# Attention loop of a fused layer: next step's scores, maximum and exponentials issued ahead of this step's transposes

### What is the reference?

```python
# x: (1, 8192, 4096)
x = layernorm(x + attn(x))
x = layernorm(x + ffn(x))          # per-head ffn on permuted channels

def attn(x):
    q, k, v = split(conv1d(x, conv_w) + conv_b, 3)     # 3 taps, 4096 -> 3 * 1024
    # in blocks of 128 tokens, 16 heads of 64:
    qh, kh, vh = q @ wq + bq, k @ wk + bk, v @ wv + bv
    scores = where(causal, qh * scale @ kh.T, -1e9)    # 128 x 128 per block and head
    p = softmax(scores, axis=-1)
    return ((p @ vh) @ wo + bo) @ proj_w + proj_b
```

### What does the change do?

The probabilities get two buffers. TensorE issues the scores of step it+1 before it waits for the probabilities of step it; VectorE takes the maximum of step it+1 after the multiplication of step it and before the copy of the transposes; ScalarE makes the exponentials of step it+1 before it moves the output of step it. Eight `tensor_scalar` become one `tensor_mul` with a broadcast operand, and the copy of the transposes is made on 32-bit words.

```diff
-        self.p = bf(SC2, 0, 8, 128)
+        self.p = bf(AR, 48128, 2, 8, 128)
@@ TensorE
-    for it in range(16):
+    def scores(it):
...
         mm.then_inc(S['pe_sc'], 1)
+
+    t.wait_ge(S['act_qkv'], 48)
+    t.wait_ge(S['dve_khz'], 2)
+    scores(0)
+    for it in range(16):
+        b, hg, pr = it // 2, it % 2, it % 2
+        if it < 15:
+            scores(it + 1)
         t.wait_ge(S['dve_p'], it + 1)
         if it >= 2:
             t.wait_ge(S['dve_pt'], it - 1)
         for hl in range(8):
             mm = t.transpose(M.ptbank[pr][:, hl * 128:(hl + 1) * 128],
-                             M.p[:, hl, :], M.c_ident[:, :])
+                             M.p[:, pr, hl, :], M.c_ident[:, :])
@@ VectorE
+    def row_max(it):
+        v.wait_ge(S['pe_sc'], it + 1)
+        v.reduce_max(M.nmx[:, it % 2:it % 2 + 1], M.scores(it % 2), axis=AX.X,
+                     negate=True).then_inc(S['dve_red'], 1)
+
+    row_max(0)
     for it in range(16):
         pr = it % 2
-        v.wait_ge(S['pe_sc'], it + 1)
-        v.reduce_max(M.nmx[:, pr:pr + 1], M.scores(pr), axis=AX.X,
-                     negate=True).then_inc(S['dve_red'], 1)
         v.wait_ge(S['act_exp'], it + 1)
-        v.reduce_sum(M.ssum8, M.p, axis=AX.X).then_inc(S['dve_soft'], 1)
+        if it:
+            v.wait_ge(S['dve_p'], it)
+        v.reduce_sum(M.ssum8, M.p[:, pr, :, :], axis=AX.X).then_inc(S['dve_soft'], 1)
         v.wait_ge(S['dve_soft'], 2 * it + 1)
         v.reciprocal(M.rec8, M.ssum8).then_inc(S['dve_soft'], 1)
         v.wait_ge(S['dve_soft'], 2 * it + 2)
-        for hl in range(8):
-            op = v.tensor_scalar(M.p[:, hl, :], M.p[:, hl, :],
-                                 M.rec8[:, hl:hl + 1], None, ALU.mult)
-        op.then_inc(S['dve_p'], 1)
+        v.tensor_mul(M.p[:, pr, :, :], M.p[:, pr, :, :],
+                     M.rec8.unsqueeze(2).broadcast_to([128, 8, 128])).then_inc(S['dve_p'], 1)
+        if it < 15:
+            row_max(it + 1)
         v.wait_ge(S['pe_tp'], it + 1)
         if it >= 2:
             v.wait_ge(S['pe_o'], it - 1)
-        v.tensor_copy(M.pT2[:, pr, :], M.ptbank[pr]).then_inc(S['dve_pt'], 1)
+        v.tensor_copy(M.pT2[:, pr, :].bitcast(I32),
+                      M.ptbank[pr].bitcast(I32)).then_inc(S['dve_pt'], 1)
@@ ScalarE
+    def exp(it):
+        s.wait_ge(S['dve_red'], it + 1)
+        if it >= 2:
+            s.wait_ge(S['pe_tp'], it - 1)
+        s.activation(M.p[:, it % 2, :, :].rearrange("p a b -> p (a b)"), M.scores(it % 2),
+                     AF.Exp, bias=M.nmx[:, it % 2:it % 2 + 1]).then_inc(S['act_exp'], 1)
+
+    exp(0)
     for it in range(16):
         b, hg, pr = it // 2, it % 2, it % 2
-        s.wait_ge(S['dve_red'], it + 1)
-        if it >= 1:
-            s.wait_ge(S['pe_tp'], it)
-        s.activation(pf, M.scores(pr), AF.Exp,
-                     bias=M.nmx[:, pr:pr + 1]).then_inc(S['act_exp'], 1)
+        if it < 15:
+            exp(it + 1)
         s.wait_ge(S['pe_o'], it + 1)
```

More of the change, by code:

```diff
@@ L245, in tensor_prog @@
         mm.then_inc(S['pe_qkv'], 1)
-    for it in range(16):
+    def scores(it):
         b, hg, pr = it // 2, it % 2, it % 2
         sc8 = M.scores(pr).rearrange("p (j n) -> p j n", j=8)
-        if it == 0:
-            t.wait_ge(S['act_qkv'], 48)
-            t.wait_ge(S['dve_khz'], 2)
         if it >= 2:
@@ L628, in scalar_prog @@
         op.then_inc(S['act_qkv'], 1)
-    pf = M.p.rearrange("p a b -> p (a b)")
+    def exp(it):
[5 more added lines that the diff above has]
+    exp(0)
     for it in range(16):
         b, hg, pr = it // 2, it % 2, it % 2
-        s.wait_ge(S['dve_red'], it + 1)
-        if it >= 1:
-            s.wait_ge(S['pe_tp'], it)
-        s.activation(pf, M.scores(pr), AF.Exp,
-                     bias=M.nmx[:, pr:pr + 1]).then_inc(S['act_exp'], 1)
+        if it < 15:
+            exp(it + 1)
         s.wait_ge(S['pe_o'], it + 1)
```

### Where does the old version spend its time?

How to read it: one execution, slowest core, us unless ns; L and a number is a source line. 1 busy time by engine, 2 the same in 40 slices (tenths; PEclk the granted TensorE clock), 3 DMA queues, 4 the chain that set the end, 5 groups by cost and what they waited for, 6 DMA issues and landing times.

```text
span 1561.1 us, 18519 instructions; the slowest of 8 cores (1531.6 to 1561.1 us)
## 1 busy us (share of the span) xinstructions
PE 1250.7 (80%) x5968; PEld 553.4 (35%) x5968; DVE 881.8 (56%) x1205; ACT 561.8 (36%) x600; POOL 164.3 (11%) x175
## 2 busy tenths in 40 slices
PE   2768999999999999999994332598879899988800
PEld 0223444444444444444442222333323333333300
DVE  5997666766667676665203444213243555576783
ACT  1112333333333333332452111234336676766600
POOL 1000000000000000000000000000300232135363
PEclk9789999999999999999996555698979999999955
DMA  8875777677777767778807900059867993475342
GB/s 261 279 238 182 224 230 233 224 230 230 228 225 228 233 223 233 231 227 214 149 1 110 159 0 1 1 85 287 278 212 192 172 200 119 88 147 151 108 168 102
DMA packets 61935, 277.15 MB, mean 178 GB/s; under 512 B 7104, under 2 KB 7152, under 8 KB 56336
## 3 DMA queue, kind: packets, MB, share of 16 engines
q1 hardware_dynamic: 43264, 201.38, 40.8%
q0 software_dynamic: 18576, 74.59, 22.4%
HBM read 283.28 MB, written 33.55 MB: 203 GB/s over the span
## 4 chain that ended last, share of the span: by engine, by line
PE 70%; DVE 12%; issue 7%; DMA 4%; ACT 4%; POOL 1%; DVEq 1%; ACTq 0%; SPq 0%; POOLq 0%
PE PS L220 41%; PE PS L344 7%; PE PS L244 5%; PE PS L367 5%; PE PS L381 5%; PE PS L299 2%; PE PS L320 2%; ACT AR L682 2%; DVE AR L547 2%; DVE AR L492 1%; DMA y<-AR 1%; DVE AR L484 1%; DVE AR L487 1%; DMA AR<-conv_w 1%; ACT AR L636 1%
## 5 line engine op out<-in xcount | busy, mean ns | idle before, releaser
L220 PE MATMUL PS<-AR 128*128 128x512 bf16 x3072 | 682.7, 386 | 62.5 <-DVE AR L431 57.5
L220 PEld LDWEIGHTS PS<-AR 128*128 128x128 bf16 x3072 | 304.2, 99 | 440.5 <-issue 90.9
L608 ACT ACTIVATE AR<-AR 128x1024 bf16<-128x1024 f32 x192 | 202.9, 1057 | 503.9 <-PE PS L220 491.1
L468 DVE TENSOR_TENSOR AR<-AR 128x512 bf16<-128x512 f32 x192 | 132.9, 692 | 145.2 <-PE PS L220 137.2
L463 DVE TENSOR_TENSOR AR<-AR 128x512 f32<-128x512 f32 x192 | 132.7, 691 | 41.5 <-DVE AR L469 20.3
L682 ACT ACTIVATE AR<-PS 128x1024 bf16<-128x1024 f32 x128 | 124.4, 1022 | 81.3 <-PE PS L367 76.5
L367 PE MATMUL PS<-AR 128*128 128x512 bf16 x512 | 124.2, 382 | 24.4 <-ACT AR L682 18.0
L344 PE MATMUL PS<-AR 128*128 128x512 bf16 x512 | 122.0, 392 | 22.9 <-issue 13.6
L469 DVE TENSOR_TENSOR AR<-AR 128x512 bf16<-128x512 f32 x192 | 131.3, 684 | 0.0
L558 DVE SCALAR_TENSOR_TENSOR AR<-PS,c_projb,AR 128x512 f32<-128x512 f32 x64 | 47.1, 747 | 130.8 <-PE PS L344 86.5
L381 PE MATMUL PS<-AR 128*128 128x512 bf16 x512 | 115.7, 379 | 1.0 <-DVE AR L539 1.0
(11 more groups left out here) (81 smaller groups left out, 928.2 us busy)
## 6 DMA issues: line engine op xcount, KB each, us to landing
AR<-conv_w SPq DMA_DIRECT2D x192, 768.0 KB, 5.9
AR<-ffn POOLq DMA_DIRECT2D x23, 1024.0 KB, 39.6
AR<-xeo SPq DMA_DIRECT2D x16, 1026.0 KB, 9.4
AR<-xT SPq DMA_DIRECT2D x32, 512.0 KB
y<-AR SPq DMA_DIRECT2D x32, 512.0 KB
AR<-proj_w POOLq DMA_DIRECT2D x4, 2048.0 KB, 47.4
AR<-wq POOLq DMA_DIRECT2D x1, 2048.0 KB, 25.3
AR<-wk POOLq DMA_DIRECT2D x1, 2048.0 KB, 20.0
```

The source lines that it names most:

```text
L220: mm = t.matmul(M.bank((c % 2) * 4 + j), M.U[:, i % 2, u, k, :], M.V[:, g * 4 + k, j, :], start=(i % 8 == 0 and k == 0) if c > 1 else (g = ...
L468: v.tensor_add(M.Uf[:, i % 2, 2, :], M.tsum, w[:, 2, :])
L608: s.activation(M.Uf[:, i % 2, 0:2, :], M.wstage[:, i % 3, 0:2, :], AF.Identity).then_inc(S['act_u'], 1)
```

### What were the times without the change?

| | value |
|---|---|
| median of 3 runs | 1553.67 us |
| profiled execution, its own time | 1562.63 us |
| its span (slowest core) | 1561.1 us |
| spans of the eight cores | 1531.6 to 1561.1 us |
| PE busy, share of the span | 1250.7 us, 80% |
| DVE busy | 881.8 us, 56% |
| ACT busy | 561.8 us, 36% |
| first and last start of the loop's maximum | 830.6 and 988.9 us |
| in 910 to 990 us: PE, DVE, ACT busy of 80 us | 27.66, 34.91, 12.59 us |
| in 910 to 990 us: granted TensorE clock, DMA share | 0.50, 0.00 |
| in 1000 to 1040 us: PE busy of 40 us, clock | 38.44 us, 0.92 |

### What did the forecast say?

No engine was the limit, but one chain through all of them, 10.58 us a step, falling to 5.6: 15 steps gain 75 us, so 1553.7 becomes 1479, less one for TensorE's clock, 1478 us, range 1466 to 1492.

### Faster or slower?

The changed kernel takes 1478.2 us (median; 1473.19 to 1481.39, 4 runs), the kernel before 1553.29 us beside it: a ratio of 0.95, 95% interval [0.9436, 0.9565], so 75 us less. The profiled execution took 1481.39 us, with a span of 1479.8 us on the slowest core (1452.5 to 1479.8 us).

The account below looks back on a forecast made before the run.

Parts of the forecast that it names:

- That TensorE, the copy and the value matmuls would leave the circle: Attention loop: transposes, copy, value matmuls and next scores no longer stand between a multiplication and the next maximum.
- That the circle left over would be maximum, exponentials, sum, reciprocal and multiplication: Attention loop after the change: only VectorE with ScalarE still goes round, 5.6 us a step instead of 10.58.
- The sum of 5.6 us a step: New loop step: maximum 1.37, exponentials 1.23, sum 1.22, reciprocal 0.41, hand-overs included, multiplication 1.3, gap about 0.08 us.
- the multiplication with its gap: VectorE in the new step: one multiplication put at 1.3 us, from a 1.22 us row, plus about 0.08 of gap.
- That the copy would hide under the exponentials, ending 0.5 us before them: New loop step: the copy ends at 2.1 us, before the exponentials at 2.6 let the sum begin.
- that the next scores would be ready with 0.6 us to spare: TensorE's side work in the new step: next scores there 4.96 us after the multiplication, inside 5.6, at clock 0.50.
- That VectorE works for about 5.5 us in an old step: Old loop step of 10.58 us: VectorE works for about 5.5 us of it.
- One microsecond for a TensorE that comes out of the loop at full clock: Start of the output stage: full clock regained in a denser loop may give 2 or 3 us; one counted.
- The way to a slower kernel, a broadcast multiplication of 6.3 us: VectorE's broadcast multiplication in the loop: 6.3 us instead of 1.3, kernel 1555 to 1570 us; chance of slower 0.01.

### Why was the prediction right?

The forecast was 1478 us (1466 to 1492), and 1478.2 was measured. Main cause: the order of issue. Before, each of the 16 steps of the attention loop was a circle through all engines, 10.55 us long on average: maximum, exponentials, sum, reciprocal, multiplications, transposes, copy, value matmuls, next scores, next maximum. After, the step is 5.42 us, and only VectorE and ScalarE are in its circle. 15 times the difference is 77 us; the medians differ by 75 us, so the loop accounts for the whole gain, within the scatter.

- *That TensorE, the copy and the value matmuls would leave the circle*: shown. With the new order but the eight multiplications and the 16-bit copy put back, the kernel took 1481.53 us and a step 5.63; with only the scores issued ahead 1511.42 us and 7.81 us a step. So of 77 us, 41 come from the scores ahead, 33 from the earlier maximum and exponentials (no run separates the two), 3 from the one multiplication. With the mask matmuls left out, a step of the kernel before shrank from 10.55 to 9.69 us and one of the changed kernel not at all (5.42 and 5.43).
- *That the circle left over would be maximum, exponentials, sum, reciprocal and multiplication*: shown. The starts in the trace follow in that order with gaps of 0.18 us and less between one's end and the next one's start, and with exponentials over half the columns, 0.42 us shorter, a step lost 0.42 us where nothing else came in and 0.38 on average.
- *The sum of 5.6 us a step*: measured 5.44 in a regular step. The mis-sized term is the multiplication with its gap, put at 1.3 + 0.08 us and measured at 1.15 from its start to the next maximum. It takes 1.23 us, and the maximum, with nothing to wait for, starts 0.08 us before its recorded end where a gap was expected. The hand-over from the exponentials to the sum was 0.18 us, 0.06 more than counted. That is 0.17 us a step, 2 to 3 us in all.
- *That the copy would hide under the exponentials, ending 0.5 us before them, and that the next scores would be ready with 0.6 us to spare*: both hold, with less room. The copy ended 0.26 us before the exponentials. From the end of the multiplication over transposes, copy, value matmuls and scores to the earliest start of the maximum it took 4.95 us (4.84 to the scores' end, and the 0.11 that the maximum of the old loop started behind them), where 4.96 had been added up; the maximum itself started 0.40 us after that, since the step was shorter than counted.
- *That VectorE works for about 5.5 us in an old step*: misread. Its operations in one step of the trace before add up to 4.72 us (1.22, 1.22, 0.20, 1.39 and 0.69). No term of the sum rests on it.
- *One microsecond for a TensorE that comes out of the loop at full clock*: not there. The granted clock was 0.52 to 0.54 on average in the new loop (0.51 before), with PE busy 62% of 870 to 910 us; it was 1.00 for 1.5 us of one step, but 0.50 from 910 us to the loop's end. The output stage began at 0.50 in both kernels: its first matmuls follow each other every 0.43 us, and the clock rose 6 us after its start, before and after.
- *The way to a slower kernel, a broadcast multiplication of 6.3 us*: it took 1.23 us. Put into the old order, the one multiplication and the 32-bit copy together gave a ratio of 0.9967 [0.9933, 1.0], from 0.16 us a step.

The loop brought 2 us more than the sum had (77 and not 75) and the output stage one less; both are within the scatter of the runs (1473 to 1481 us), so the last digit of the forecast is luck, and the step length is what it got right.

### What carries over to other kernels?

Where no engine is busy and a step repeats to the hundredth of a microsecond, write the step down as a circle of starts, and ask which members belong to this iteration's result and which to the next one's input. Everything that only the result needs can be issued behind the next input's work; the new step is the sum of what is left with its hand-overs, provided that the rest fits in as slack, and that must be added up as well (4.95 of 5.4 us here). Fusing operations inside such a circle is worth only their own difference, here 3 of 77 us.

The next limit is near, and it is TensorE's side chain: with the exponentials over half the columns most steps took 5.00 to 5.04 us, and in every second one the maximum had to wait for the scores. An estimate from the rows gives the same: 4.95 us from the end of the multiplication to the next maximum, and 0.08 that a maximum which need not wait starts before that end, make 5.03 us at a granted clock of 0.50.

### What did the runs show of the hardware?

- A copy of 1024 16-bit columns out of PSUM and one of the same bytes as 512 32-bit words both take 0.69 us on VectorE. The Trainium skill, "VectorE: DVE Perf Modes", section on the TRN2 errata, gives the recast as a trick that "halves DVE time"; the measurement says otherwise for this source in PSUM. The perf-mode tier table of the same page of the Trainium skill lets a `tensor_copy` with an operand in PSUM reach at most twice the base rate. The pair of equal times would follow if the 16-bit copy had that already; no run here shows it.
- The one multiplication, bf16 data by a broadcast 32-bit operand, takes 1.23 us for 1024 columns, no less than an fp32 one (1.22). The Trainium skill's formula for an fp32 `tensor_tensor` ("VectorE: DVE Perf Modes", the section on the TRN2 errata), (N + 151) / 0.96 ns, gives an estimate of 1.224 us for 1024 columns, and the trace agrees.
- A VectorE operation that waits for nothing starts 0.08 to 0.09 us before the recorded end of the one in front: the maximum behind the one multiplication (877.29 against 877.38) and behind the eight (874.98 against 875.07), and behind the copy with only the scores issued ahead (875.99 against 876.07). With a wait that ends on the operation in front there are 0.10 to 0.11 us between them (sum, reciprocal and multiplication). The Trainium skill, "VectorE: DVE Perf Modes", section "The DRAIN you can't avoid", says that an operation that is not held starts earlier; the trace agrees.
